# The last group's x1 on ScalarE, and every engine's list of work in a new order

### What does this kernel compute?

```python
def lstm_last(Wih, Whh, bih, bhh, xs):          # xs [N, p, H]; zero start; last hidden state
    def step(carry, x_t):
        h, c = carry
        i, f, g, o = split(x_t @ Wih.T + h @ Whh.T + bih + bhh, 4)
        c = sigmoid(f) * c + sigmoid(i) * tanh(g)
        h = sigmoid(o) * tanh(c)
        return (h, c), None

h = relu(einsum('ts,bsh->bth', adj, x @ Wg0 + bg0))
h = relu(einsum('ts,bsh->bth', adj, h @ Wg1 + bg1))
for p in (1, 2, 3, 4):                          # windows of p nodes, in place
    nw = 128 // p
    last = lstm_last(Wih[p-1], Whh[p-1], ..., h[:, :nw*p].reshape(128*nw, p, 128))
    h[:, arange(nw)*p + p-1] = last
x1 = layernorm(x + h)                           # no affine part, eps 1e-5

q, k, v = heads(x1 @ W)                         # 4 heads of 32
scores = q k^T / sqrt(32) + where(adj == 0, -inf, 0)
out = layernorm(x1 + softmax(scores) v)
```

### What does the change do?

For the last group x1 is normalised by ScalarE, as an activation with scale rstd and bias offset = minus_mean * rstd, in place of VectorE's (x + minus_mean) * rstd. GpSimd computes that offset, one small product more for each of the four quads. A mask in integer form, edge_t, is made once. Pieces of the code that the new lists don't call (C, f, g on GpSimd, FORGET_BY_POOL) come with it. The five lists and the PSUM bank of every PE item are new from the first lines on; the work items are the same, and so is the engine of each but for x1 (x on DVE becomes y on ACT in group 7). Shown of the lists are their ends.

```diff
 HI_BY_ACT = (256, 336, 512)
+GATE_ORDER = (I_, G_, F_, O_)
+FORGET_BY_POOL = False
 
 
 def gates_of(u):
-    return (I_, G_, O_) if UNITS[u][1] == 0 else (I_, G_, F_, O_)
+    return tuple(i for i in GATE_ORDER if i != F_ or UNITS[u][1] > 0)
 
 ORDER = {
     "PE": """
...
-        7cU3/5 5e33/4 6e01/3 6q3/2 6k3/6 6s20/0 6h1/4 6s21/1 7cV0/3 6s22/7 7cV2/4 6s23/2 7o0/5 7cV1/6 5m31/4
-        7cV3/0 6m00/5 6e02/1 6e10/6 6e03/4 6e11/1 7o1/6 6v3/4 6s30/3 6s31/1 6s32/7 6s33/5 6h2/4 6m10/2 6m01/6
-        7o2/3 6e12/1 7o3/4 6e13/7 6e20/0 6h3/2 6e21/5 6m11/3 7t0/1 6e22/7 6e23/2 7v0/0 7k0/5 7q0/6 7t2/4 6m20/7
-        6e30/1 6e31/2 7k2/3 7q2/5 6m21/6 6e32/1 7t1/4 6e33/2 7v2/3 6m30/1 7q1/2 7k1/4 7v1/7 7s00/3 7t3/0 7s01/2
-        7s02/3 7s03/6 6m31/1 7k3/5 7v3/4 7q3/1 7s20/7 7s21/0 7s22/2 7h0/3 7s10/6 7s23/5 7s11/4 7s12/3 7s13/1
-        7e00/6 7e01/7 7e02/4 7e03/3 7h1/6 7h2/0 7s30/7 7m00/1 7s31/4 7s32/2 7s33/3 7e10/5 7m01/6 7e11/0 7e12/7
-        7e13/1 7m10/4 7e20/5 7h3/2 7e21/0 7m11/6 7e22/7 7e23/1 7m20/3 7e30/5 7e31/2 7m21/0 7e32/4 7e33/7 7m30/1
-        7m31/6
+        0g00/0 0g10/1 0g01/2 0g11/3 0g02/4 0g12/5 0g03/6 0g13/7 0cA0/0 0g20/1 0cA2/2 0g30/3 0g21/4 0cA3/5 0g31/6
...
+        7cR1/1 6s12/0 7cR3/7 6k2/4 6q2/3 6s13/6 6e00/4 6e01/3 7cU0/5 6t3/4 7cU2/3 6v2/0 7cU1/3 7cU3/6 6k3/4
+        6q3/3 5m31/1 6s20/5 6e02/2 6s21/4 6e03/1 6v3/2 6h1/5 6s22/3 6s23/1 7cT0/5 6m00/4 7cT2/7 7cT1/3 7cT3/1
+        7o0/7 7o1/6 6e10/3 6h2/7 6s30/3 6m01/6 6e11/7 6e12/3 6s31/5 6e13/7 6s32/2 6s33/0 7t0/5 6m10/4 7cV0/1
+        7t1/2 7cV2/3 6e20/4 7cV1/6 7q0/7 7k0/5 6m11/0 7v0/4 7cV3/3 6e21/7 6h3/0 6e22/6 6e23/5 6m20/7 7q1/1 7k1/6
+        7o2/4 7o3/2 7v1/5 6e30/0 6m21/3 6e31/1 7s00/4 6e32/2 7s01/7 6e33/0 7s02/1 7s03/3 6m30/4 7t2/2 7h0/0
+        7k2/5 6m31/7 7q2/6 7s10/1 7v2/3 7t3/4 7s11/2 7e00/0 7s12/7 7e01/5 7s13/6 7k3/1 7e02/0 7q3/4 7e03/2 7v3/5
+        7m00/7 7s20/0 7s21/1 7s22/2 7s23/4 7h1/7 7m01/0 7s30/6 7s31/1 7s32/7 7s33/2 7e10/3 7h2/4 7e11/6 7e12/1
+        7e13/4 7m10/3 7e20/7 7e21/6 7h3/0 7m11/1 7e22/4 7e23/2 7m20/7 7e30/0 7e31/6 7m21/3 7e32/1 7e33/4 7m30/2
+        7m31/5
     """,
...
     "ACT": """
...
-        7cU3 5e33 6e01 7nU 6q3 7iU 6k3 7cV0 7cV2 7cV1 7cV3 6e02 6e10 6e03 6e11 7nV 6v3 7iV 6e12 6e13 6e20 6e21
-        7t0 6e22 6e23 7v0 7k0 7q0 7t2 6e30 6e31 7k2 7q2 6e32 7t1 6e33 7v2 7q1 7k1 7v1 7t3 7k3 7v3 7q3 7e00 7e01
-        7e02 7e03 7e10 7e11 7e12 7e13 7e20 7e21 7e22 7e23 7r0 7e30 7e31 7e32 7e33 7r1 7r2 7r3
...
+        7iR 7cT0 7iU 7cT2 7cT1 7cT3 6e10 6e11 7nT 7y0 7iT 7y1 6e12 7t0 6e13 7cV0 6e20 7cV2 7q0 7cV1 7k0 7t1 7v0
+        7cV3 6e21 6e22 7nV 6e23 7iV 7q1 7k1 7v1 6e30 6e31 6e32 6e33 7y2 7t2 7y3 7k2 7q2 7v2 7t3 7e00 7e01 7k3
+        7e02 7q3 7e03 7v3 7e10 7e11 7e12 7e13 7e20 7e21 7e22 7e23 7e30 7e31 7r0 7e32 7e33 7r1 7r2 7r3
...
     "DVE": """
...
-        6s20 7aV 7y0 6s21 7fV 5m31 7b0 5B3 7o0 7dV 6s22 6m00 6v3 6s23 7y1 6s30 7uV 6s31 6p2 7b1 6h2 6s32 7jV
-        6m10 6s33 7y2 6p3 7b2 6h3 7o1 7x0 6m01 7o2 7y3 7t0 7b3 7x2 6m11 7k0 7q0 7t2 6B1 7o3 7x1 7k2 7x3 7t1 6m20
-        7v2 7v0 7q1 7s00 6m21 6B0 6m30 7q2 7k1 6m31 6B2 7v1 7t3 7s01 7s02 7s03 7k3 7p0 7v3 7h0 7q3 7s10 7s20
-        7s11 6B3 7s12 7s21 7s13 7s22 7p1 7s23 7h1 7p2 7e01 7h2 7s30 7m00 7e03 7s31 7s32 7m01 7e11 7s33 7p3 7B0
-        7h3 7e13 7m10 7O0 7e21 7m11 7m20 7B1 7O1 7e23 7m21 7e31 7m30 7e33 7B2 7m31 7O2 7B3 7O3
...
+        6s23 7jU 7aT 6p2 7fT 7y0 7y1 7b0 7b1 7o0 7o1 6h2 6s30 7dT 6v3 6v2 7uT 6s31 6m00 7jT 6s32 6m10 6m01 7t0
+        6s33 6B0 7aV 7q0 6m11 6p3 7fV 7k0 7dV 7v0 7t1 7uV 6h3 7jV 7q1 7y2 7y3 6m20 7b2 6m21 7s00 7o2 7b3 7v1
+        7s01 7k1 7s02 7o3 7s03 6m30 7p0 7t2 7h0 6B2 6B1 6m31 7k2 7q2 7s10 7t3 7s11 6B3 7s12 7e01 7k3 7q3 7m00
+        7s20 7s13 7s21 7p1 7e03 7h1 7s22 7v2 7s23 7s30 7p2 7s31 7h2 7s32 7m01 7s33 7e11 7B0 7p3 7e13 7h3 7m10
+        7m11 7e21 7v3 7O0 7m20 7e23 7B1 7m21 7O1 7e31 7e33 7m30 7B2 7m31 7O2 7B3 7O3
     """,
...
-             "n": ["eps_done1", "rstd_done1"], "N": ["eps_done2", "rstd_done2", "offset_done2"],
-             "x": ["x1_done_pool"], "r": ["out_done_pool"], "e": ["prob_lo_pool"], "m": ["z_done"]},
+             "C": [n + "2" for n in ("pair_done", "half_done", "square_done", "eps_done", "rstd_done", "offset_done")],
+             "n": ["eps_done1", "rstd_done1", "offset_done1"], "N": ["eps_done2", "rstd_done2", "offset_done2"],
+             "x": ["x1_done_pool"], "r": ["out_done_pool"], "e": ["prob_lo_pool"], "f": ["prob_kept", "prob_lo_pool"],
...
-EITHER = {"x1": (("x1_done_pool", "x"), ("x1_done_dve", "x")), "out": (("out_done_pool", "r"), ("out_done_act", "r")),
-          "prob_lo": (("prob_lo_pool", "e"), ("prob_lo_dve", "e")), "root1": (("rstd_done1", "b"), ("rstd_done1", "n"))}
+EITHER = {"x1": (("x1_done_pool", "x"), ("x1_done_dve", "x"), ("x1_done_act", "y")), "out": (("out_done_pool", "r"), ("out_done_act", "r")),
+          "prob_lo": (("prob_lo_pool", "e"), ("prob_lo_pool", "f"), ("prob_lo_dve", "e")),
+          "forget": (("forget_done", "f"), ("forget_pool", "g")), "offset2": (("offset_done2", "C"), ("offset_done2", "N")),
+          "root2": (("rstd_done2", "B"), ("rstd_done2", "C")), "root1": (("rstd_done1", "b"), ("rstd_done1", "n"))}
...
+        edge_t = sb("edge_t", [P, T], I32)
...
                     pool.tensor_tensor(rstd[:, i, cut], var_own[:, i, cut], minus_half[:],
                                        ALU.pow).then_inc(S["rstd_done" + n], 1)
-                    if n == "2":
-                        pool.wait_ge(S["rstd_done2"], after("rstd_done2", g, piece, q))
-                        pool.tensor_tensor(offset[:, cut], minus_mean[:, i, cut], rstd[:, i, cut],
-                                           ALU.mult).then_inc(S["offset_done2"], 1)
+                    pool.wait_ge(S["rstd_done" + n], after("rstd_done" + n, g, piece, q))
+                    pool.tensor_tensor(offset[:, i, cut], minus_mean[:, i, cut], rstd[:, i, cut],
+                                       ALU.mult).then_inc(S["offset_done" + n], 1)
...
-            def normalise_result(g, q):
-                act.wait_ge(S["offset_done2"], after("offset_done2", g, "N", q))
-                for b in range(QB):
-                    r = q * QB + b
-                    ins = act.activation(x1[:, g % 2, r, :], x1[:, g % 2, r, :], ACT.Identity, bias=offset[:, r:r + 1],
-                                         scale=rstd[:, 1, r:r + 1])
-                ins.then_inc(S["out_done_act"], 1)
+            def normalise(n):
+                def go(g, q):
+                    i = int(n) - 1
+                    sem_name, count = done_by("offset2", g, q) if n == "2" else ("offset_done1", after("offset_done1", g, "n", q))
+                    act.wait_ge(S[sem_name], count)
+                    for b in range(QB):
+                        r = q * QB + b
+                        ins = act.activation(x1[:, g % 2, r, :], x1[:, g % 2, r, :], ACT.Identity,
+                                             bias=offset[:, i, r:r + 1], scale=rstd[:, i, r:r + 1])
+                    ins.then_inc(S["out_done_act" if n == "2" else "x1_done_act"], 1)
+                return go
...
             run("ACT", {"w": weights, "x": wqkv_high, "g": graph, "c": gate_act, "n": cell_tanh, "i": hidden_high,
                         "t": high("turn", "t"), "q": high("query", "q"), "k": high("key", "k"), "v": value_high,
-                        "e": expo, "r": normalise_result})
+                        "e": expo, "y": normalise("1"), "r": normalise("2")})
...
+                dve.tensor_scalar(edge_t[:], adj_t[:], 0.0, None, ALU.not_equal).then_inc(mask_done, 1)
```

More of the change, by code:

```diff
@@ L24 @@
 BF16 = mybir.dt.bfloat16
+I32 = mybir.dt.int32
 ALU = mybir.AluOpType
@@ L75 @@
[L75 to L79, removed]
@@ new lines @@
+        0cT2/6 0cT1/2 0o1/7 0o0/5 0cT3/0 2cA0/4 2cA2/6 2cA3/5 1cN0/2 3g03/7 1cN2/6 1cN1/3 1cN3/1 1cM0/4 3g20/7
+        1cM2/0 1cM1/6 0t0/3 1cM3/0 0cV0/7 3g21/2 0cV2/5 0cV1/6 0q0/4 0cV3/3 2cB0/2 3g22/5 2cB2/1 0v0/0 2cB3/6
+        1cO0/7 3g13/4 0o2/5 1cO2/1 0o3/3 1cO3/0 1cP0/2 0t1/5 1cP2/1 1cP3/3 2cC0/6 0k0/7 2cC2/1 3g30/4 2cC3/2
+        1cQ0/0 3g23/1 1cQ2/4 3g31/7 1cQ1/6 1cQ3/3 0t2/7 1cR0/4 3g32/1 1cR2/2 0s00/6 0k1/5 1cR1/1 0s01/2 1cR3/0
+        0q2/6 2cE0/7 0s02/5 2cE2/2 2cE3/6 1cS0/3 0s03/2 0v1/5 1cS2/7 4g00/1 0q1/2 0k2/4 0t3/7 1cS1/5 0v2/1
@@ new lines @@
+        1cS3/2 2cD0/4 4g01/6 2cD2/5 0v3/7 0q3/3 0h0/6 0k3/1 2cD3/5 2cG0/0 0s10/7 2cG2/3 3g33/1 2cG1/4 0s11/2
+        2cG3/6 1cU0/7 0s12/3 1cU2/5 0e00/1 1cU1/2 4g10/4 1cU3/0 1cT0/3 0s13/5 0e01/1 4g11/6 0e02/2 1cT2/4 0h1/7
+        1o1/5 1cT1/1 1o0/0 1cT3/6 3cA0/7 0e03/2 3cA2/4 0s30/5 3cA3/1 2cF0/0 0m00/3 4g02/2 0e10/4 2cF2/5 4g03/7
+        2cF3/3 2cI0/2 4g12/4 2cI2/6 4g20/5 2cI3/0 3cB0/1 0s20/7 3cB2/4 0s21/6 3cB3/2 0s22/5 1cV0/3 0s23/7 1cV2/4
+        0s31/6 1cV1/1 1t0/0 1cV3/4 2cH0/5 1k0/2 1q0/0 2cH2/7 0h2/1 2cH1/3 4g13/2 2cH3/0 1o2/7 3cE0/1 0e11/6
@@ new lines @@
+        3cE2/4 4g21/3 3cE3/2 3cC0/5 1s00/7 3cC2/6 4g22/4 1o3/1 3cC3/3 2cK0/0 0s32/7 2cK2/6 0s33/4 2cK1/1 4g30/5
```

(84 more changed lines are left out.)

380 lines of the change are left out of this document (158 added, 222 removed).

### Where does the old version spend its time?

One profiled execution on the slowest core, in us unless ns is written; L12 is line 12 of the kernel. 1 busy time (PEld: TensorE's weight loads), 2 busy tenths in 40 slices (PEclk: granted clock), 3 DMA queues, 4 the chain that ended last, 5 costly groups with the idle time before them and its releaser, 6 DMA issues.

```text
span 873.6 us, 21057 instructions
## 1 busy us (share of the span) xinstructions
PE 831.4 (95%) x7856; PEld 615.7 (70%) x7856; DVE 707.7 (81%) x1652; ACT 646.7 (74%) x1321; POOL 425.1 (49%) x954
## 2 busy tenths in 40 slices
...
DMA packets 101220, 71.19 MB, mean 81 GB/s; under 512 B 9216, under 2 KB 100224, under 8 KB 101120
## 3 DMA queue, kind: packets, MB, share of 16 engines
...
## 4 chain that ended last, share of the span: by engine, by line
PE 87%; POOL 5%; DMA 2%; DVE 2%; SPq 1%; issue 1%; ACT 1%; ACTq 0%; POOLq 0%; DVEq 0%
PE ps L798 11%; PE ps L799 11%; PE ps L800 11%; PE ps L802 6%; PE ps L804 6%; PE ps L803 6%; PE ps L773 3%; PE ps L775 3%; PE ps L777 3%; PE ps L771 3%; PE ps L863 3%; PE ps L860 3%; PE ps L887 2%; PE ps L884 2%; PE ps L748 2%; PE ps L750 2%
## 5 line engine op out<-in xcount | busy, mean ns | idle before, releaser
L946 ACT ACTIVATE ps<-ps,bias_half 128x256 f32<-128x256 f32 (+2 forms) x448 | 237.0, 537 | 94.9 <-PE ps L804 78.6
L722 POOL TENSOR_TENSOR prob_lo<-prob_t 128x512 f16<-128x512 f32 x120 | 125.6, 1052 | 112.3 <-ACT prob_t L981 112.0
L798 PE MATMUL ps<-state_hi,w_hi 128*128 128x256 f16 (+2 forms) x528 | 162.1, 307 | 0.3 <-ACT gate_g L946 0.3
L800 PE MATMUL ps<-state_lo,w_hi 128*128 128x256 f16 (+2 forms) x528 | 161.5, 306 | 0.0
L799 PE MATMUL ps<-state_hi,w_lo 128*128 128x256 f16 (+2 forms) x528 | 161.4, 306 | 0.0
L672 POOL TENSOR_TENSOR mean_sum<-stats 128x4 f32<-128x4 f32 x56 | 11.6, 207 | 245.2 <-DVE stats L1100 245.2
L946 ACT ACTIVATE gate_g<-ps,bias 128x512 f32<-128x512 f32 (+2 forms) x176 | 100.7, 572 | 31.5 <-PE ps L804 20.1
L1066 DVE SCALAR_TENSOR_TENSOR ps<-ps,tanh_c 128x512 f32<-128x512 f32 (+2 forms) x176 | 95.5, 546 | 31.0 <-ACT tanh_c L956 30.1
L804 PE MATMUL ps<-run_lo,w_hi 128*128 128x256 f16 (+2 forms) x384 | 115.8, 301 | 0.0
L803 PE MATMUL ps<-run_hi,w_lo 128*128 128x256 f16 (+2 forms) x384 | 115.7, 301 | 0.0
L802 PE MATMUL ps<-run_hi,w_hi 128*128 128x256 f16 (+2 forms) x384 | 115.7, 301 | 0.0
...
## 6 DMA issues: line engine op xcount, KB each, us to landing
...
```

Source lines behind the costliest of these rows:

```text
L722: pool.tensor_tensor(prob_lo[:, b, :, :], prob_t[:, b, :, :], prob_hi[:, b, :, :], ALU.subtract).then_inc(S["prob_lo_pool"], 1)
L798: pe.matmul(o, w_hi[:, 0, w, :], in_hi, start=True, stop=False)
L800: mm = pe.matmul(o, w_hi[:, 0, w, :], in_lo, start=False, stop=t == 0)
L946: act.activation(dst, gate_bank(g, u, i), ACT.Tanh, bias=bc[:, w:w + 1], scale=scale).then_inc(S["gate_act"], 1)
```

### How fast was the old version?

| | |
|---|---|
| median of 3 runs | 877.78 us (877.6 to 878.75) |
| the profiled execution | 875.42 us, span 873.6 us |
| PE busy | 831.4 us, 95% of the span |
| VectorE (DVE) busy | 707.7 us, 81% |
| ScalarE (ACT) busy | 646.7 us, 74% |
| GpSimd (POOL) busy | 425.1 us, 49% |
| mean granted clock | 0.982 |

### What happened to the run time?

The kernel now needs 0.65% less time.

The changed kernel takes 872.39 us (median of 6 runs, 869.16 to 874.98), the kernel before 878.15 us beside it (877.6 to 879.29). The ratio is 0.9935, with a 95% interval of 0.9917 to 0.9953. A second set of four runs on another occasion gave 872.66 us, ratio 0.992 (0.9892 to 0.9948).

The account below looks back on a forecast made before the run. TensorE sets the time to about 750 us; in the last 100 us VectorE and GpSimd are near 85% and hand work to each other. With 8 us back less 1 to 2 of gaps, 877.8 - 6.8 = 871 us, range 862 to 881.

Parts of the forecast that it names:

- x1 on ScalarE: Last group's x1: 1.92 us on ScalarE against 2.22 on VectorE; path gains next to nothing, VectorE sheds some 9 us.
- The order shortens what stands behind V: Last 100 us: unit V ends later, but quads 0 and 1 start ahead of it and gaps behind have less to hold.
- 8 us of idle time were to come back: From 775 to 850 us: about half of the 16.8 us that TensorE loses was expected back.
- 1 to 2 us of new gaps in the middle: Middle of the kernel, where TensorE is always busy: the new order opens gaps that cost 1 to 2 us.
- About 20 us of TensorE's work ahead of V: Group 6's exponent, score and mixing items and quad 0's t, q, k, v go before V's last gates, about 20 us.
- The way to the other side: Quads 2 and 3 behind V: V ends 15 us later, rest shrinks only 10, 883 us; slower by over 0.2%: 0.22.

### Why was the prediction right, and where its terms were off?

- **The outcome.** 871 us with 862 to 881 was forecast; 872.4 us was measured. The main cause of the gain is that the new lists put work of the last two groups ahead of the end of the LSTM, and that x1 on ScalarE keeps VectorE free for the LSTM's cell work meanwhile. The last cell product of unit V, the LSTM's last unit, starts at 804.0 us in place of 793.3, 10.7 later, and the stretch behind it is 63.4 us in place of 80.3, 16.9 shorter. The span fell by the difference, 6.2 us. A second profile of the changed kernel has V at 805.8 us and 63.3 us behind it.
- **The order shortens what stands behind V.** This step held. In every kernel with the new order of the last 170 us that stretch was 63 to 66 us: 65.5 with x1 on VectorE, 64.7 with the old order up to 700 us. With the old order there it was 80.0 with x1 on ScalarE, and 82.2 even behind the new order's first 700 us.
- **x1 on ScalarE was mis-sized.** The prediction gave the path next to nothing from it and put the gain down to the order, with the relief of VectorE as a help without a number. In the new order it is worth about 4.5 us: with x1 back on VectorE the kernel took 877.18 us (ratio 0.9986, 0.9967 to 1.0004), against 872.66. In the old order it is worth nothing: 878.87 us, ratio 0.999. Neither part alone gives the gain. The reason is when x1 falls due. In the old order it came after V, when nothing of the LSTM is left to hold up; in the new one x1 of quads 0 and 1 falls due ahead of V, while the cell work of the unit in front of V still passes through VectorE. The prediction compared durations, 2.22 us against 1.92, and missed this: what counted was what stood behind x1 in VectorE's list. Eight instructions of x1's size but of no use in that place, 3.01 us in all, with x1 still on ScalarE, made TensorE wait for 3.1 us ahead of V's gates. From the statistics of quads 0 and 1 to the end that profile took 84.3 us, against 79.3 and 79.2 in the changed kernel and 84.7 with x1 on VectorE. The median time rose by only 2.0 us, with overlapping intervals, so the size is less sure than the cause.
- **8 us of idle time were to come back.** This was twice too much: from 750 us on TensorE was idle for 33.8 us before and for 29.8 in both profiles of the changed kernel, 4.0 less. That the time still came out near 871 is in part luck, as a term that the prediction didn't have made up for it: TensorE's busy time there fell from 89.76 to 87.56 us in the first profile, 2.2 less, though only to 89.28 in the second. The clock has a part in it. From 775 to 800 us TensorE was busy for 22.26 us at a granted clock of 1.00, in the kernel before for 20.05 us at 0.94. A mask product of 128x512 takes some 380 ns at a granted clock of 1.00 and 631 to 634 at the longest, where the clock had fallen; from 780 us on its mean was 407 ns in place of 434.
- **1 to 2 us of new gaps in the middle.** It was 1.2 us: up to 750 us TensorE did 740.41 us of work in place of 741.61.
- **About 20 us of TensorE's work ahead of V was too much.** TensorE was busy for 51.08 us behind V before and for 38.29 after, 12.8 less, and V ended 10.7 us later.
- **The way to the other side** had V end 15 us later and the rest shrink by only 10, for 883 us. With x1 on VectorE in the new order something near it happened: V ended 16.5 us later (809.8 - 793.3), the rest shrank by 14.8 (80.3 - 65.5), and the profile's span was 875.3 us against 873.6. The medians, 877.18 and 878.8 us, can't be told apart.
- **Left open.** How much of the order's worth lies before 700 us: cutting and joining the lists there opened gaps of 1.8 and 4.8 us in TensorE's work between 700 and 750 us, so that the times (876.33 and 889.25 us) don't tell. The PSUM banks are new together with the order, and no run parts the two, though the wait of 3.1 us is one for a bank. How much the fallen clock costs behind such a wait was not measured apart either.
